# A Swin transformer block on one Trainium2 core: 128 units written out instead of a loop over image pairs, and the score shift placed by four stationary tables per row group

## The chip, the cores and the metric

One core of a Trainium2 chip runs the whole program in one launch. The metric is device time in microseconds (us), from the first instruction of the program to the last. The engines are TensorE (PE in the rows; PEld is its weight load), VectorE (DVE), ScalarE (ACT), GpSimd (POOL) and SyncE (SP), which issues the transfers of images.

## The reference, cut to what matters

The input is 32 images of 56 x 56 positions with 128 channels. The block normalises each position, rolls the image by 3 rows and 3 columns, cuts it into windows of 7 x 7 = 49 positions, and runs attention with 16 heads of 8 channels in each window:

```python
h = jnp.roll(_layernorm(x, norm1_g, norm1_b), shift=(-SS, -SS), axis=(1, 2))
hw = windows(h)                                # (-1, 49, 128)
q, k, v = split(hw @ qkv_w + qkv_b)            # 16 heads of 8 channels
attn = einsum('bhnd,bhmd->bhnm', q * SCALE, k) + bias[None]
attn = softmax(attn + MASK, axis=-1)
ow = einsum('bhnm,bhmd->bhnd', attn, v) @ proj_w + proj_b
x = shortcut + roll_back(ow)
m = gelu(_layernorm(x, norm2_g, norm2_b) @ fc1_w + fc1_b)
return x + m @ fc2_w + fc2_b
```

All data are float32. The softmax takes the largest score of each row away before the exponential.

## The kernel before

The images go through in 16 pairs, and each pair in 8 **units**: a unit is one row of windows of both images, 16 windows, 112 x 7 positions. There are 128 units. A software pipeline runs three of them at once: while the attention of unit n runs, TensorE also makes queries, keys and values of unit n+1 (the front) and the MLP of unit n-2 (the back).

The 16 windows of a unit are four **groups** of four windows (g = 0 to 3), so there are 512 groups. A group's scores stand transposed (keys on the partitions) in the four PSUM banks of S, one bank for each of four row groups of heads (RG = 4, 32 partitions each), and in a bank four windows of 98 columns, 392 in all. A group takes these steps; line numbers are those of the profile.

1. `scores_for_max` (TensorE, L824 and L833): bias and bfloat16 scores, queries on the partitions, for the row maxima alone. L833 is 16 matmuls, one for each window and row group, each with 128 stationary columns, 32 rows and 98 moving columns.
2. `maxima` (VectorE, L615): the negated row maxima, into `mneg`.
3. `turn_maxima` (TensorE, L840): turns them into bank P, 49 columns with 128 combinations of row group, window and head on the partitions.
4. `shift_rows` (VectorE, L623): spreads these 49 columns to 392 by a product with the 0/1 table `spread` of 8 columns (window, head), so that on each partition only the columns of its own window are not zero. It writes the tile `shift` in bfloat16.
5. `scores` (TensorE): L852 adds the shift to all rows of S by the 0/1 table `select`, one matmul of 392 columns for each row group; L857 adds the float32 scores, 16 matmuls of 98 columns in the same row groups, which the trace counts as 32.
6. `biased_scores` (VectorE, L606): adds the position bias and writes `probs`; ScalarE takes the exponential (L517).
7. `weigh_values` (TensorE, L869 and L876, into bank P) for the group before, then `heads_out` (VectorE, L629 and L637): the reciprocal of the sums, and the division, which frees bank P.

S and bank P exist once. Bank P is shared: beside the weighed values it takes the transposes T2a of the back (L793, copied out by ScalarE in L490), the keys Kb of the front (L799), one chunk of the MLP, and the turned maxima. Every use of a bank counts on two semaphores, `bank_full` and `bank_free`.

The order on each engine is written by hand. The first pair is written out with constant counts. The other 15 pairs run in one loop (`nc.Fori`, L1006 on TensorE) whose body is 8 units, on every engine. In the loop the awaited counts depend on the loop's register, so registers are computed between the matmuls. Where a second wait would fall on one instruction, `wait_apart` puts a wait and an increment of a semaphore that nobody reads into the queue ahead of it, in the first pair too:

```python
        def wait_apart(e, signal, value):
            e.wait_ge(signal, value)
            e.sem_inc(passed[e.engine], 1)
```

The loop knows no last unit, so unit 127 also makes a front for a unit that does not exist, and maxima for a group that does not exist.

Of the kernel before, what the change touches and what calls it, by code (L numbers as in the profile page):

```python
# [36 lines left out]
def shape_constants():  # L37
# [29 lines left out]
    select = np.zeros((RG, 32, 2, HALF), np.float32)  # L67
    spread = np.zeros((RG, 32, 4, 2), np.float32)
# [11 lines left out]
    h["select"] = select.reshape(128, 128).astype(bf16)  # L80
    f["spread"] = spread.reshape(128, 8)
# [20 lines left out]
F32_PARTS = (("perm", TOK), ("ident", TOK), ("spread", 8), ("ones", 64), ("mask", 3 * N), ("parts", 4))  # L102
BF16_PARTS = (("both", 128), ("turn", 2 * N), ("select", 128))
# [3 lines left out]
def bank_uses(j):  # L107

    return [("T1a", "G0"), ("T1b", "G1"), ("T2a", "P"), ("T2b", "G0"), ("H0", "P"),
# [5 lines left out]


def bank_plan():


    of_back = {"T2": 2, "Ma": 2, "Mb": 2, "Fa": 2, "Fb": 2, "Pa": 1, "Pb": 1}  # L120

    def lay(uses):
        n, at = dict.fromkeys(("P", "G0", "G1", "G2"), 0), {}
        for key, b in uses:
            at[key + (b,)] = n[b]
            n[b] += 1
        return at, n

    front = [(("front", x), b) for x, b in (("T1a", "G0"), ("T1b", "G1"), ("Qa", "G2"), ("Qb", "P"), ("Ka", "G0"),
                                            ("Kb", "G1"), ("Va", "G2"), ("Vb", "G0"), ("turn", "P"))]  # L130
    every = [((j, x), b) for j in range(UNITS) for x, b in bank_uses(j)]
    first = []
    for (j, x), b in every:
        if j < of_back.get(x[:2], 0):
            continue
        first.append(((j, x), b))
    tail = [(("tail", x), b) for x, b in
            [("H", "P"), ("T2a", "G0"), ("T2b", "G1"), ("Ma0", "G1"), ("Ma1", "G0"), ("Ma2", "G1"), ("Ma3", "G0"),
             ("Pa", "G2"), ("Pb", "P"), ("Mb0", "G1"), ("Mb1", "G0"), ("Mb2", "G1"), ("Mb3", "G0"),
             ("Fa", "G2"), ("Fb", "P"),  # L140
             ("T2a'", "G0"), ("T2b'", "G1"), ("Ma0'", "G1"), ("Ma1'", "G0"), ("Ma2'", "G1"), ("Ma3'", "G0"),
             ("Mb0'", "G1"), ("Mb1'", "G0"), ("Mb2'", "G1"), ("Mb3'", "G0"), ("Fa'", "G2"), ("Fb'", "P")]]
    return [lay(u) for u in (front, first, every, tail)]


def swin_program(nc, x, vectors, table, qkv_w, proj_w, proj_b, fc1_w, fc2_w, fc2_b, k_hot, k_f32, k_bf16, out):
    NP = x.shape[0] // 2
    LAST = NP * UNITS
    (front_at, n_front), (first_at, n_first), (every_at, n_every), (tail_at, n_tail) = bank_plan()

    with ExitStack() as ctx:
# [9 lines left out]
        def views(packed, sizes):  # L161

            at, found = 0, {}
            for n, width in sizes:
# [11 lines left out]
        both, select = h["both"], h["select"]  # L176
# [27 lines left out]
        shift = sb("shift", [128, SLOT], BF16)  # L204
# [33 lines left out]
        passed = {e.engine: sem(f"passed_{n}") for n, e in (("pe", nc.tensor), ("dve", nc.vector), ("pool", nc.gpsimd),  # L238
                                                             ("sp", nc.sync))}
# [4 lines left out]
        def used(p, key, b):  # L244

            if isinstance(p, str) and p == "front":
                return front_at[("front", key, b)]
            if isinstance(p, str):
                return n_front[b] + n_first[b] + (NP - 1) * n_every[b] + tail_at[("tail", key, b)]
            if isinstance(p, int) and p == 0:  # L250
                return n_front[b] + first_at[key + (b,)]
            return p * n_every[b] + (n_front[b] + n_first[b] - n_every[b] + every_at[key + (b,)])

        def place(p, key):

            at = {"front": front_at, "tail": tail_at}.get(p if isinstance(p, str) else "", every_at)
            key = (p, key) if isinstance(p, str) else key
            return next(b for b in BANKS if key + (b,) in at)
# [6 lines left out]
        def wait_full(e, p, key):  # L265
            b = place(p, key)
            e.wait_ge(bank_full[b], used(p, key, b) + 1)
            return BANKS[b], bank_free[b]

        def drained(p, key):  # L270
            b = place(p, key)
            return bank_free[b], used(p, key, b) + 2
# [6 lines left out]
        def total(p, j, per=1):  # L279

            return p * (UNITS * per) + j * per
# [781 lines left out]
```

## Time and profile before

| what | value |
|---|---|
| time, median of 3 runs | 4621.67 us (4618.56 to 4621.8) |
| the profiled execution, its own time | 4625.63 us |
| its span, first to last instruction | 4623.8 us |
| TensorE busy | 4479.5 us (97%) |
| VectorE busy | 3868.0 us (84%) |
| ScalarE busy | 2914.4 us (63%) |
| GpSimd busy | 2342.9 us (51%) |
| mean granted TensorE clock | 0.994 of full speed |

Busy time counts the instructions that compute; register, branch and semaphore instructions are not in it. Ends of matmuls are modelled and overlap the next matmul, so starts tell more than ends there.

### The profile page before, as it was taken

How to read it: one execution, taken by the hardware profiler on the slowest of the kernel's cores; microseconds unless marked ns; L12 is line 12 of the kernel's file. 1: busy time of each engine (PE TensorE's matmuls, PEld its weight loads, DVE VectorE, ACT ScalarE, POOL GpSimd, SP SyncE). 2: the span in 40 equal slices, each digit the busy share in tenths (PEclk: the TensorE clock that was granted, in tenths of full speed). 3: DMA queues.
4: the chain of work that ended last, by engine and by line, in shares of the span. 5: the costliest groups of instructions: out<-in, count | busy, mean ns of one | idle time of the engine just before them, and what ended most of it. 6: DMA issues, size and time to landing. Idle time of an engine off the chain costs nothing. (4 is left out here: it accounts for less than half of the span.)

```text
span 4623.8 us, 219223 instructions
## 1 busy us (share of the span) xinstructions
PE 4479.5 (97%) x94885; PEld 3447.5 (75%) x94885; DVE 3868.0 (84%) x7859; ACT 2914.4 (63%) x3854; POOL 2342.9 (51%) x2329
## 2 busy tenths in 40 slices
PE   5999999999999999999999999999999999999998
PEld 3777777777777777777777777777777777777776
DVE  6888888888888888888888888888888888888886
ACT  3666666666666666666666666666666666666665
POOL 3545544554455455545544554455445545554553
PEclk8999999999999999999999999999999999999999
DMA  1010001000100000000001000000000010001000
GB/s 49 20 27 27 24 26 28 24 24 27 27 24 24 27 27 24 27 25 27 24 26 29 24 24 27 27 24 24 27 28 24 24 28 27 24 26 28 24 24 27
DMA packets 222317, 121.19 MB, mean 26 GB/s; under 512 B 16703, under 2 KB 221039, under 8 KB 221263
## 3 DMA queue, kind: packets, MB, share of 16 engines
q1 hardware_dynamic: 219640, 106.26, 8.2%
q8 instruction: 783, 12.83, 1.2%
q10 hardware_dynamic: 1792, 1.26, 0.1%
q14 instruction: 102, 0.84, 0.1%
HBM read 55.77 MB, written 51.69 MB: 23 GB/s over the span
## 5 line engine op out<-in xcount | busy, mean ns | idle before, releaser
L419 POOL TENSOR_TENSOR rstd<-vareps,minus_half 112x7 f32<-112x7 f32 x258 | 387.3, 1501 | 2183.6 <-DVE vareps L598 2180.4
L422 POOL TENSOR_SCALAR xn<-X,moments,rstd 112x128 f32<-112x128 f32 x1806 | 1405.7, 793 | 54.6 <-POOL rstd L419 54.6
L615 DVE TENSOR_REDUCE mneg<-S 113x32 bf16<-113x1568 f32 x513 | 918.9, 1791 | 348.9 <-PE S L833 344.0
L517 ACT ACTIVATE probs<-probs 113x1568 f32<-113x1568 f32 x512 | 772.9, 1510 | 653.1 <-DVE probs L606 651.6
L606 DVE TENSOR_TENSOR probs<-S,bias 113x1568 f32<-113x1568 f32 (+1 forms) x640 | 924.0, 1460 | 243.5 <-PE S L857 242.7
L899 PE MATMUL G<-w,gT 128*112 128x128 f32 x7120 | 929.1, 280 | 3.5 <-issue 1.7
L899 PEld LDWEIGHTS G<-w,gT 128*112 128x112 f32 x7120 | 820.3, 177 | 30.8 <-issue 1.9
L629 DVE RECIPROCAL inv<-P 128x196 f32<-128x196 f32 x512 | 702.4, 1372 | 1.9 <-PE P L840 1.9
L890 PE MATMUL G<-h2T,w 128*128 128x448 f32 (+1 forms) x1796 | 679.4, 515 | 4.0 <-ACT h2T L490 2.3
L522 ACT ACTIVATE gT<-G,vec 128x448 f32<-128x448 f32 (+1 forms) x898 | 532.8, 593 | 196.1 <-PE G L890 156.8
L876 PEld LDWEIGHTS P<-probs,vb 113*32 113x32 f32 x32768 | 488.3, 110 | 12.7 <-issue 1.2
L857 PE MATMUL S<-qs,ks 32*113 32x98 f32 x16384 | 488.3, 256 | 0.0
L857 PEld LDWEIGHTS S<-qs,ks 32*113 32x113 f32 x16384 | 487.8, 175 | 0.0
L869 PE MATMUL P<-probs,f_pack 113*32 113x196 f32 x8192 | 460.8, 339 | 24.4 <-ACT h2T L490 4.0
L876 PE MATMUL P<-probs,vb 113*32 113x49 f32 x32768 | 478.9, 207 | 1.1 <-issue 1.1
L485 ACT ACTIVATE hT<-G,vec 128x448 f32<-128x448 f32 (+1 forms) x258 | 167.4, 704 | 476.5 <-PE G L793 476.5
L890 PEld LDWEIGHTS G<-h2T,w 128*128 128x128 f32 x1796 | 321.5, 191 | 183.2 <-issue 96.9
L588 DVE BATCH_NORM_STATS2 stats<-X 112x6 f32<-112x128 f32 x1806 | 371.8, 277 | 16.4 <-DMA X<-in_x 16.3
L623 DVE TENSOR_TENSOR shift<-P,f_pack 128x392 bf16<-128x392 f32 x513 | 288.3, 562 | 56.9 <-PE P L840 46.3
L869 PEld LDWEIGHTS P<-probs,f_pack 113*32 113x32 f32 x8192 | 255.4, 109 | 105.1 <-issue 47.5
L498 ACT ACTIVATE qs<-G,part_bias,f_pack 128x392 f32<-128x392 f32 x514 | 307.6, 681 | 11.7 <-PE G L799 6.2
L508 ACT COPY vb<-G 49x512 f32<-49x512 f32 x516 | 298.0, 577 | 6.1
(72 smaller groups left out, 5471.5 us busy)
## 6 DMA issues: line engine op xcount, KB each, us to landing
X<-in_x SPq DMA_DIRECT2D x262, 112.0 KB
out_dram<-X SPq DMA_DIRECT2D x256, 112.0 KB
X<-in_x SPq DMA_DIRECT2D x262, 84.0 KB
out_dram<-X SPq DMA_DIRECT2D x256, 84.0 KB
gT<-k_hot SPq DMA_DIRECT2D x1, 1200.5 KB
w<-in_fc_w ACTq DMA_DIRECT2D x2, 256.0 KB, 6.8
vb<-k_hot SPq DMA_DIRECT2D x1, 384.5 KB
bias_scratch<-probs SPq DMA_DIRECT2D x6, 42.9 KB, 1.8
```

The source lines that it names most:

```text
L419: pool.tensor_tensor(rstd[i][:], vareps[i][:], minus_half[:], ALU.pow).then_inc(rstd_done[i], 1)
L422: last = pool.tensor_scalar(dst[:, t, :], src[:, t, :], moments[i][:, t, 0:1], rstd[i][:, t:t + 1], ALU.subtract, ALU.mult)
L517: nc.scalar.activation(tile, tile, ACT.Exp).then_inc(probs_ready, 1)
L522: nc.scalar.activation(gT[:, c, t:t + n], bank[:, 0:n], ACT.Gelu, bias=bias1[:, c:c + 1]).then_inc(free, 1)
L606: last = dve.tensor_tensor(probs[g % 2][USED, :, cols].rearrange("p r (m c) -> p r m c", m=n), S[USED].rearrange("p (r c) -> p r c", r=RG) ...
L615: dve.tensor_reduce(mneg[USED, 8:136].rearrange("p (r x) -> p r x", r=RG)[:, :, 0:8], S[USED].rearrange("p (r c) -> p r c", r=RG)[:, :, 0: ...
L629: dve.reciprocal(inv[:], PV[:, SUMS]).then_inc(inverted, 1)
L857: last = mm(S[USED, first:first + PAIR].rearrange("p (h q) -> p h q", h=2), ks[rows, i, 4 * g + w, 0:ROWS_USED], qs[rows, i, 4 * g + w].re ...
L869: mm(PV[32 * r:32 * r + 32, SUMS].rearrange("p (w q) -> p w q", w=4), ones[USED, h, :], tiles[:, r, h], start=(h == 0), stop=(h == 1))
L876: mm(PV[32 * r:32 * r + 32, first:first + N], vb[i][USED, 4 * g + w, left:left + 32], tiles[:, r, h, w], start=(h == 0), stop=(h == 1))
L890: mm(bank[:, 0:n], w1[:, c * C:(c + 1) * C], h2T[:, t:t + n], start=True, stop=True).then_inc(full, 1)
L899: last = mm(BANKS[b][0:TOK, i * C:(i + 1) * C], gT[:, c, t:t + TOK], w2[:, c, :], start=(c == 0), stop=(c == 3))
```

## The change

Two things change together.

The loop goes: all 128 units (`for n in range(LAST)`) are written out in every engine's program, with constant counts from one plan of bank uses (`plan[n, x]`). `wait_apart` and its semaphores go; waits stand on the instruction that needs them, and a second one in a wait alone ahead of it. Loads and stores get constant addresses. The front of unit 127, the maxima after the last group and three loads at the end are left out.

The shift is spread over 98 columns (two heads) and no longer over 392. Placing it by window moves into the stationary operand: `select` has four tables per row group, one per window, and 16 matmuls of 98 columns take the place of four of 392. The constants grow by 384 bfloat16 columns and shrink by 6 float32 columns.

```diff
-    select = np.zeros((RG, 32, 2, HALF), np.float32)
-    spread = np.zeros((RG, 32, 4, 2), np.float32)
+    select = np.zeros((RG, 32, 4, 2, HALF), np.float32)
+    spread = np.zeros((RG, 32, 2), np.float32)
...
-        select[:, 8 * p + 2 * w + e, e, :N] = 1
-        spread[:, 8 * p + 2 * w + e, w, p] = 1
+        select[:, 8 * p + 2 * w + e, w, e, :N] = 1
+        spread[:, 8 * p + 2 * w + e, p] = 1
...
-        shift = sb("shift", [128, SLOT], BF16)
+        shift = sb("shift", [128, PAIR], BF16)
...
-        def wait_free(e, p, key):
-            b = place(p, key)
-            e.wait_ge(bank_free[b], used(p, key, b) + 1)
+        def wait_free(e, n, x):
+            b, before = plan[n, x]
+            if before:
+                e.wait_ge(bank_free[b], before)
             return BANKS[b], bank_full[b]
...
-        def wait_apart(e, signal, value):
-            e.wait_ge(signal, value)
-            e.sem_inc(passed[e.engine], 1)
...
             def shift_rows():
-                shape = [128, 8, N]
+                shape = [128, 2, N]
                 return dve.tensor_tensor(shift[:].rearrange("p (a q) -> p a q", q=N),
                                          PV[:, TURNED].unsqueeze(1).to_broadcast(shape),
                                          spread[:].unsqueeze(2).to_broadcast(shape), ALU.mult).then_inc(shift_set, 1)
...
-            def scores(p, j, g):
-                group = total(p, j, 4) + g
-                pe.wait_ge(reduced, group + 1)
-                wait_apart(pe, shift_set, group + 1)
-                i = j % 2
-                for r in range(RG):
-                    rows = slice(32 * r, 32 * r + 32)
-                    mm(S[:, BANK * r:BANK * r + SLOT], select[rows, :], shift[rows, :], start=True, stop=False)
+            def scores(n, g):
+                pe.wait_ge(reduced, GROUPS * n + g + 1)
+                pe.wait_ge(shift_set, GROUPS * n + g + 1)
+                i = n % 2
+                for w in range(4):
+                    for r in range(RG):
+                        rows = slice(32 * r, 32 * r + 32)
+                        first = BANK * r + PAIR * w
+                        mm(S[:, first:first + PAIR], select[rows, w, :], shift[rows, :],
+                           start=(w == 0), stop=False)
...
-            def weigh_values(i, g, groups_done):
-                wait_apart(pe, probs_ready, groups_done)
+            def weigh_values(n, x, group):
+                wait_free(pe, n, x)
+                pe.wait_ge(probs_ready, group + 1)
...
-            for j in range(UNITS):
-                unit(0, j)
-            with nc.Fori(1, NP, engines=engines_of(pe), hint_back_edge=True) as p:
-                for j in range(UNITS):
-                    unit(p, j)
+            for n in range(LAST):
+                front, back = n + 1 < LAST, n >= 2
+                for g in range(GROUPS):
+                    group = GROUPS * n + g
+                    more = group + 1 < GROUPS * LAST
+                    scores(n, g)
...
```

Two places in TensorE's order show it. The first is where the values of the last group of a unit are weighed, in g = 0 of the next unit; before, in the loop's body (the awaited names are semaphores; `free_P` is bank P being free, `probs_ready` the exponentials):

```order
L824 MATMUL S<-bias_max,bf_pack 64x392 [waits scored]
L824 MATMUL S<-bias_max,bf_pack 64x392 x7
L833 MATMUL S<-ks,qs 128x98 x16
L276 REGISTER_ALU
L869 MATMUL P<-probs,f_pack 32x196 [waits free_P,probs_ready]
L869 MATMUL P<-probs,f_pack 32x196 x7
L876 MATMUL P<-probs,vb 32x49 x32
```

and now (L721, L730, L773 and L780 are these lines in the changed file):

```order
L721 MATMUL S<-bias_max,bf_pack 64x392 [waits scored]
L721 MATMUL S<-bias_max,bf_pack 64x392 x7
L730 MATMUL S<-ks,qs 128x98 x16
L773 MATMUL P<-probs,f_pack 32x196 [waits probs_ready,free_P]
L773 MATMUL P<-probs,f_pack 32x196 x7
L780 MATMUL P<-probs,vb 32x49 x32
```

The register computation is gone, the order of the two waits is turned round, and the two increments that came with them (not among the rows) are gone too. The second place is the beginning of g = 1, where the shift is added; before, in the loop's body:

```order
L799 MATMUL G<-hT,wqkv 128x392 [waits free_G2]
L799 MATMUL G<-hT,wqkv 128x392 [waits free_G0]
L852 MATMUL S<-shift,bf_pack 128x392 [waits reduced,shift_set]
L852 MATMUL S<-shift,bf_pack 128x392 x3
L857 MATMUL S<-qs,ks 113x98 x16
L262 REGISTER_ALU
L799 MATMUL P<-hT,wqkv 128x392 [waits free_P]
```

and now (L694, L753 and L759 stand for L799, L852 and L857):

```order
L694 MATMUL G<-hT,wqkv 128x392 [waits free_G2]
L694 MATMUL G<-hT,wqkv 128x392 [waits free_G0]
L753 MATMUL S<-shift,bf_pack 128x98 [waits shift_set,reduced]
L753 MATMUL S<-shift,bf_pack 128x98 x15
L759 MATMUL S<-qs,ks 113x98 x16
L694 MATMUL P<-hT,wqkv 128x392 [waits free_P]
```

Four matmuls have become 16, and the keys Kb that follow the scores still wait for bank P. VectorE's order within a group is the same as before.

## Rows read from the trace of the kernel before

**Rows 1.** The page: span, then busy time of each engine (share of span, instructions).

```profile
span 4623.8 us, 219223 instructions
...
PE 4479.5 (97%) x94885; PEld 3447.5 (75%) x94885; DVE 3868.0 (84%) x7859; ACT 2914.4 (63%) x3854; POOL 2342.9 (51%) x2329
```

**Rows 2.** L852 by window: duration min/median/max, first and last start (units 3-8, 8-120, 17-23).

```profile
L852 PE MATMUL S<-shift,bf_pack x84: 334/336/337, 159.3 to 333.2; 32*128 32x392 bf16 x84
...
L852 PE MATMUL S<-shift,bf_pack x1796: 320/336/365, 333.2 to 4297.7; 32*128 32x392 bf16 x200
...
L852 PE MATMUL S<-shift,bf_pack x100: 334/336/338, 652.5 to 862.7; 32*128 32x392 bf16 x100
```

**Rows 3.** Timeline at a jump of the loop: start, duration, instructions, idle before.

```profile
2028.06 1.11 PE L899 MATMUL G<-w,gT 128*112 128x128 f32 x8
...
2028.26 0.57 DVE L623 TENSOR_TENSOR shift<-P,f_pack 128x392 bf16<-128x392 f32 x1 [0.32 <-PE P L840]
...
2030.82 0.35 PE L852 MATMUL S<-shift,bf_pack 32*128 32x392 bf16 x4 [1.66 <-issue]
```

**Rows 4.** Timeline in the loop, g = 0 of a unit to the beginning of g = 1.

```profile
2066.32 0.35 PE L852 MATMUL S<-shift,bf_pack 32*128 32x392 bf16 x4
...
2066.50 0.94 PE L857 MATMUL S<-qs,ks 32*113 32x98 f32 x32
2067.37 0.43 DVE L637 TENSOR_TENSOR oT<-P,inv 128x98 f32<-128x98 f32 x2
...
2067.37 0.89 PE L793 MATMUL G<-f_pack,xn 112*128 112x112 f32 x7
2067.71 1.78 DVE L606 TENSOR_TENSOR probs<-S,bias 113x1568 f32<-113x1568 f32 x1
...
2069.56 0.72 ACT L490 ACTIVATE h2T<-P,vec 128x448 f32<-128x448 f32 x1 [0.25 <-PE P L793]
...
2069.64 0.53 PE L824 MATMUL S<-bias_max,bf_pack 49*64 49x392 bf16 x8
...
2070.10 0.38 PE L833 MATMUL S<-ks,qs 32*128 32x98 bf16 x16
...
2070.58 0.89 PE L869 MATMUL P<-probs,f_pack 113*32 113x196 f32 x16
...
2073.58 0.55 DVE L623 TENSOR_TENSOR shift<-P,f_pack 128x392 bf16<-128x392 f32 x1
...
2074.69 0.35 PE L852 MATMUL S<-shift,bf_pack 32*128 32x392 bf16 x4
...
2074.87 0.95 PE L857 MATMUL S<-qs,ks 32*113 32x98 f32 x32
2075.45 0.42 DVE L637 TENSOR_TENSOR oT<-P,inv 128x98 f32<-128x98 f32 x2
...
2075.93 0.18 PEld L799 LDWEIGHTS P<-hT,wqkv 128*128 128x128 f32 x1 [0.28 <-DVE oT L637]
```

**Rows 5.** Groups of instructions over the whole run: count, busy us, mean ns of one, idle.

```profile
L615 DVE TENSOR_REDUCE mneg<-S 113x32 bf16<-113x1568 f32 x513 | 918.9, 1791 | 348.9 <-PE S L833 344.0
...
L857 PE MATMUL S<-qs,ks 32*113 32x98 f32 x16384 | 488.3, 256 | 0.0
...
L623 DVE TENSOR_TENSOR shift<-P,f_pack 128x392 bf16<-128x392 f32 x513 | 288.3, 562 | 56.9 <-PE P L840 46.3
...
L637 DVE TENSOR_TENSOR oT<-P,inv 128x98 f32<-128x98 f32 x1024 | 218.6, 255 | 17.5
...
L833 PE MATMUL S<-ks,qs 32*128 32x98 bf16 x8208 | 190.4, 208 | 0.0
...
L833 PEld LDWEIGHTS S<-ks,qs 32*128 32x128 bf16 x8208 | 112.0, 94 | 160.9 <-issue 160.9
```

**Rows 6.** Timeline of TensorE in the first pair's last unit (written out), g = 3.

```profile
329.32 0.38 PE L833 MATMUL S<-ks,qs 32*128 32x98 bf16 x16
329.62 0.90 PE L869 MATMUL P<-probs,f_pack 113*32 113x196 f32 x16
```

**Rows 7.** Timeline of TensorE: the last unit's last group and what follows.

```profile
4575.20 0.53 PE L824 MATMUL S<-bias_max,bf_pack 49*64 49x392 bf16 x8
4575.65 0.37 PE L833 MATMUL S<-ks,qs 32*128 32x98 bf16 x16
...
4581.62 0.89 PE L869 MATMUL P<-probs,f_pack 113*32 113x196 f32 x16 [1.05 <-DVE oT L637]
```

**Rows 8.** Timeline of TensorE inside a unit of the loop, a pause amid one group of matmuls.

```profile
2398.66 0.78 PE L876 MATMUL P<-probs,vb 113*32 113x49 f32 x50
...
2400.54 0.38 PE L876 MATMUL P<-probs,vb 113*32 113x49 f32 x14 [1.11 <-issue]
```

More of the change, by code:

```diff
@@ L99, in shape_constants @@
     return k
-F32_PARTS = (("perm", TOK), ("ident", TOK), ("spread", 8), ("ones", 64), ("mask", 3 * N), ("parts", 4))
-BF16_PARTS = (("both", 128), ("turn", 2 * N), ("select", 128))
+F32_PARTS = (("perm", TOK), ("ident", TOK), ("spread", 2), ("ones", 64), ("mask", 3 * N), ("parts", 4))
+BF16_PARTS = (("both", 128), ("turn", 2 * N), ("select", 512))
 VECTORS = 11
-def bank_uses(j):
-    return [("T1a", "G0"), ("T1b", "G1"), ("T2a", "P"), ("T2b", "G0"), ("H0", "P"),
[5 rows of a table removed]
[L117 to L143, printed above, removed]
@@ L146, in swin_program, with bank_plan @@
+def bank_plan(last):
+    count, plan = {}, {}
+    for n in range(-1, last + 2):
+        for x, b in bank_uses(n, last):
+            plan[n, x] = b, count.get(b, 0)
+            count[b] = count.get(b, 0) + 1
+    return plan
 def swin_program(nc, x, vectors, table, qkv_w, proj_w, proj_b, fc1_w, fc2_w, fc2_b, k_hot, k_f32, k_bf16, out):
@@ L410, in _ @@
+            for i in range(2):
+                sp.wait_ge(y_out[i], 64 * (LAST // 2))
         @block.gpsimd
@@ L562, in _ @@
-            for j in range(UNITS):
-                unit(0, j)
-            with nc.Fori(1, NP, engines=engines_of(act), hint_back_edge=True) as p:
-                for j in range(UNITS):
-                    unit(p, j)
-            for mark in ("", "'"):
-                norm2_out("tail", "T2a" + mark, 0)
-                norm2_out("tail", "T2b" + mark, 1)
+                        hidden(n, f"Mb{c}", c, 1)
+                exponentials(n, 2)
+                exponentials(n, 3)
+                if front:
+                    if n == 0:
+                        act.wait_ge(v_cleared, 2)
+                    v_out(n, "Va", 0)
+                    v_out(n, "Vb", 1)
@@ new lines, in _ @@
+                    biased_scores(n, g)
+                    if g == 0 and n >= 3:
+                        mlp_out(n - 3, 1)
+                    if g == 1 and n >= 1:
+                        residual(n - 1)
+                    if g == 2 and n >= 1:
+                        token_stats(1, n - 1)
+                    if more:
+                        maxima(group + 1)
+                    if g == 0 and n + 2 < LAST:
+                        token_stats(0, n + 2)
+                    if g == 1 and n + 2 < LAST:
+                        token_moments(0, n + 2)
@@ L786, in _, with turn @@
                 last.then_inc(bias_full, 1)
-            def turn(p, keys, src, order, first=0):
-                for half, key in enumerate(keys, first):
-                    bank, full = wait_free(pe, p, key)
+            def turn(n, names, src, order):
+                for x in names:
+                    half = "ab".index(x[2])
+                    bank, full = wait_free(pe, n, x)
                     for i in range(HALVES[half]):
@@ L937, in unit @@
+            scores_for_max(0)
+            turn_maxima(0, -1)
+            wait_drained(-1, "Va", "Vb")
+            for n in range(LAST):
+                front, back = n + 1 < LAST, n >= 2
                 for g in range(GROUPS):
-                    scores(p, j, g)
+                    group = GROUPS * n + g
+                    more = group + 1 < GROUPS * LAST
+                    scores(n, g)
                     if g == 0:
-                        pe.wait_ge(normed[0], total(p, j + 2))
-                        turn(p, ((j, "T1a"), (j, "T1b")), xn1, perm)
-                        if there(p, j - 3):
-                            fc2(p, fb_before(p, j), 1, range(2, 3))
+                        if front:
+                            pe.wait_ge(normed[0], n + 2)
+                            turn(n, ("T1a", "T1b"), xn1, perm)
+                        if n >= 3:
+                            fc2(n - 1, 1, range(2, 3))
```

674 lines of the change are left out of this document (298 added, 376 removed), and 10 rows, old and new, of tables (VECTORS, every).

## The prediction

> **What bounds the kernel now.** I read the page first: TensorE is busy for 97% of the span, VectorE for 84% [rows 1]. Ends of matmuls are modelled, so 97% does not yet say that TensorE never waits. For that I took the starts of one line, L852, as a clock: it runs once in each group, four groups to a unit. In the first pair, which is written out, units 3 to 7 take (333.2 - 159.3)/5 = 34.78 us each. From unit 8 on, in the loop, 112 units take (4297.7 - 333.2)/112 = 35.40 us each, jumps included, and inside one iteration six units take (862.7 - 652.5)/6 = 35.03 us each [rows 2]. The same matmuls in the same order cost 0.62 us more in the loop.
>
> Next the timeline, looking at where TensorE's next start comes later than its own work asks. Three places matter.
>
> At a jump of the loop L852 starts 2.76 us after the last MLP piece, of which 1.66 us are idle [rows 3]. VectorE's shift (L623) had been ready at 2028.83, so this is not a wait for data.
>
> In g = 0, L869 starts 0.30 us after ScalarE's L490 ends (2069.56 + 0.72 = 2070.28 against 2070.58): L490 empties bank P for it [rows 4].
>
> At the beginning of g = 1, the keys Kb (L799) start 1.06 us after the scores L857 do (2074.87 to 2075.93), where the next work follows 0.87 us after L857 when nothing is waited for (2066.50 to 2067.37). The row names VectorE's L637, which ends at 2075.87 and frees bank P [rows 4].
>
> Elsewhere TensorE follows itself. The shift is not waited for either: it ends at 2074.13, and L852 starts at 2074.69, 0.56 us later [rows 4]. So VectorE's time counts only where bank P is handed over.
>
> **The change part by part.** I sum against the profiled execution's own time, 4625.6 us, which is 4.0 us (0.09%) above the median of the runs.
>
> *The loop goes.* Units 8 to 127 then run at the rate of the first pair, which has constant counts and no jump already: 120 x (35.40 - 34.78) = 74 us less. Of this 0.25 us a unit, 30 us in all, is what stands between the matmuls of an iteration (35.03 - 34.78), and the other 44 us are 2.9 us for each of 15 jumps. Bounds: 30 if the jump's pause came back in another form, 74 if nothing does. I take 74, since the pair that is written out is in the same trace.
>
> *The shorter shift.* L623 has 392 columns and takes 562 ns; L637 reads 98 columns of bank P and takes 255 ns [rows 5]. The new shift has 98 columns, so I take 255: 0.31 us less in each group. Where L852 comes next, 0.56 us of slack covers it, and the gain there is nothing. In g = 1 the L637 that Kb waits for stands behind the shift and moves up by 0.31 us, more than the wait of 1.06 - 0.87 = 0.19 us. It vanishes: 127 x 0.19 = 24 us. In g = 0, L606 starts back to back with L637 (2067.71) [rows 4], moves up by up to 0.2 us, and L824 with it. But behind it L869 waits for L490 in any case, so I count nothing.
>
> *Waits without an increment.* At L869 two waits stand one behind the other before, each followed by an increment, and the one for bank P is first. Now the exponentials' wait, which is long satisfied, is first, and L869 itself waits for bank P. With a single wait, Kb starts 0.06 us after L637's end [rows 4]. So of 0.30 us between 0 and 0.24 goes; I take 0.2, near the row with one wait: 126 x 0.2 = 25 us. The first pair has the increments, so this is not in the 74 us.
>
> *Four matmuls become 16.* The columns are the same: 4 x 392 = 16 x 98 = 1568, four row groups at a time. L833 has exactly the new form, 32 rows, 128 stationary and 98 moving columns in bfloat16. Its 16 matmuls are busy for 0.38 us in all and one lasts 0.208 us [rows 5, 6], so the last starts 0.17 us after the first, and sets of four (one for each row group) are 0.055 us apart. Sets of L857 are (0.95 - 0.256)/7 = 0.099 us apart [rows 4, 5]. Before, L857 starts 0.18 us after L852 (2074.69 to 2074.87) [rows 4]. Now it starts 0.17 us plus one more step of 0.055 to 0.099 us after, 0.22 to 0.26. That is 0.04 to 0.08 us more, since L857's first load now has only 98 columns to hide behind, not 392. I take 0.06: 512 x 0.06 = 31 us more, all on TensorE's path. Bounds: nothing, as the columns are the same (0 us), and 0.30 us from L833 to the next line, with a change of shape in it [rows 6] (0.12 more, 61 us).
>
> *The end.* After the last scores, L869 of the tail waits for VectorE's L637 until 4581.62, behind maxima that nobody needs [rows 7]: one L615 takes 1.79 us [rows 5], and its matmuls start at 4575.20 and 4575.65. With the last unit's front, which goes too, I take 6 us less, with ends of 2 (the maxima alone) and 9.
>
> *The rest.* Constants grow by under 0.1 MB at the start, 0 to 2 us; I take 0. GpSimd and ScalarE lose registers and are not waited for.
>
> Sum: 4625.6 - 74 - 24 - 25 + 31 - 6 = 4528 us, and 4524 on the scale of the median. I predict 4525 us, 2.1% less.
>
> **The rivals.** *The waits stay.* If the handovers of bank P are as late as before, for instance because L490 or the scores come later by what was gained, 49 us do not come: 4574. For it speaks that each is a wait for a chain, and that a chain can end elsewhere; against it that L637 has 0.12 us to spare in g = 1, and that L490 hangs on TensorE alone.
>
> *Each load sets the pace.* A load of L833's stationary lasts 94 ns [rows 5]. If a set of four takes as long as its load, the four sets take 0.38 us, 0.20 more than now: 102 us for 31, so 4595. For it speaks that each row group now gets four loads in a row for one; against it the 0.055 us between L833's sets, with the same loads.
>
> The Trainium skill ("TensorE: Matmul & The Clock Gate", LDWEIGHTS) gives a load the time of its stationary columns divided by 1.2 per ns, whatever its rows, which is an estimate of 107 ns for 128 columns. By it the four sets would take 0.43 us, the loss would be 128 us, and the kernel would stand at 4621, no change. The distance between L833's sets, half of that, does not bear it out.
>
> *Loads and matmuls of a row group take turns* (slower). If the next load in a row group waited for the matmul before it and nothing hid it, a set would cost 0.094 + 0.055 = 0.15 us, four 0.60, so 0.42 more in each group: 215 us for 31, and 4709. It decides from 0.25 us more in each group, as 512 x 0.25 eats the other terms' 129 us. For it speaks the four stationary tables in one row group; against it again L833, which has this pattern.
>
> *Pauses in the long program* (slower). In the loop TensorE sometimes stops amid equal matmuls, with 1.11 us idle and nothing named [rows 8]. If the written-out program paused so once a unit, 128 x 1.11 = 142 us would come: 4667. It decides from 0.7 pauses a unit. Against it: the first pair's units at 34.78 us leave no room for one.
>
> *The change does less on VectorE than it says:* if the shift took 562 ns still, only the 24 us of Kb go, 4549, still inside the range.
>
> **How the numbers follow.** The measurement tells 0.2%, about 9 us, from no change. My own sum has 0.64; it runs from 4497 on the profiled scale (no cost of the 16 matmuls) to about 4560 (their upper bound). Better than that, with more waits gone, 0.06. The waits stay, 4570 on the median's scale: 0.10. Loads at their duration, 4591: 0.08. Between the paced loads and the turns, at 0.23 to 0.27 us more in each group, lies no change: 0.03. Taking turns 0.05 and pauses 0.04, both slower. So faster 0.88, same 0.03, slower 0.09. The range 4492 to 4592 holds the sum with its bounds, the waits that stay and the paced loads.
>
> **What the profile after would show.** Units at 34.78 - 0.19 - 0.2 + 4 x 0.06 = 34.6 us throughout, with no step every eight units. A shift of about 255 ns. Kb about 0.87 us after the scores' first start, without VectorE as the one waited for. L869 within 0.1 us of L490's end. The scores starting 0.22 to 0.26 us after the first of 16 shift matmuls. Wrong it would be most of all if that last figure passed 0.4 us, or if idle time without a name stood in TensorE's timeline.

## The result and the profile after

The changed kernel takes 4517.64 us (median of 4 runs, 4516.03 to 4519.61), the kernel before 4621.73 us (4 runs, 4618.56 to 4621.8): a ratio of 0.9777, 95% interval 0.976 to 0.9794. The prediction was 4525 us. The profiled execution took 4516.5 us, 109.1 us less than the one before. Its mean granted TensorE clock is 0.996 of full speed; from unit 2 to unit 127 it is 2.4 GHz throughout, where before three stretches of together 10.2 us, each behind a jump of the loop, have 1.2 GHz.

Line numbers move. The shift's matmuls are L753 (L852 before), the scores L759 (L857), the transposes L688 (L793), queries, keys and values L694 (L799), the scores for the maxima L721 and L730 (L824, L833), the turn of the maxima L740 (L840), the weighing L773 and L780 (L869, L876). On VectorE, the shift is L544 (L623), the division L558 (L637), the biased scores L527 (L606), the maxima L536 (L615). On ScalarE, L413 (L490) copies T2a out.

The page after, to hold against [rows 1]: span, busy times with instructions, and the queue that brings instructions (packets, MB, share of 16 engines).

```profile
span 4514.7 us, 220238 instructions
...
PE 4448.8 (99%) x100922; PEld 3388.4 (75%) x100922; DVE 3714.5 (82%) x7827; ACT 2897.5 (64%) x3840; POOL 2324.7 (51%) x2311
...
q8 instruction: 796, 13.04, 1.2%
```

TensorE has some 6,000 matmuls more, is busy for 31 us less, and its share rises to 99%. The starts of L753 by stretch (count; duration min/median/max in ns; first and last start) answer to [rows 2].

```profile
L753 PE MATMUL S<-shift,bf_pack x3584: 198/202/214, 120.3 to 2049.6; 32*128 32x98 bf16 x200
...
L753 PE MATMUL S<-shift,bf_pack x4432: 202/202/214, 2057.9 to 4445.5; 32*128 32x98 bf16 x193
```

Unit 2 starts at 120.3 and unit 58 at 2057.9: 34.60 us a unit. Unit 127 starts at 4445.3 (its second shift matmuls are at 4445.5), again 34.60. There is no step every eight units any more.

The timeline from g = 0 of a unit to the beginning of g = 1 (start, duration, engine, line, instructions, idle before) answers to [rows 4].

```profile
2057.92 0.35 PE L753 MATMUL S<-shift,bf_pack 32*128 32x98 bf16 x16
...
2058.10 1.00 PE L759 MATMUL S<-qs,ks 32*113 32x98 f32 x32
...
2059.03 0.89 PE L688 MATMUL G<-f_pack,xn 112*128 112x112 f32 x7
...
2060.64 0.55 PE L688 MATMUL P<-f_pack,xn 112*128 112x112 f32 x4
...
2061.11 0.53 PE L721 MATMUL S<-bias_max,bf_pack 49*64 49x392 bf16 x8
2061.22 0.72 ACT L413 ACTIVATE h2T<-P,vec 128x448 f32<-128x448 f32 x1 [0.25 <-PE P L688]
...
2061.57 0.37 PE L730 MATMUL S<-ks,qs 32*128 32x98 bf16 x16
...
2062.00 0.90 PE L773 MATMUL P<-probs,f_pack 113*32 113x196 f32 x16
...
2066.11 0.35 PE L753 MATMUL S<-shift,bf_pack 32*128 32x98 bf16 x16
...
2066.30 1.00 PE L759 MATMUL S<-qs,ks 32*113 32x98 f32 x32
...
2067.23 0.93 PE L694 MATMUL P<-hT,wqkv 128*128 128x392 f32 x2
```

Three things are to be read here. L773 starts 0.06 us after L413 ends (2061.94 to 2062.00); the row before had 0.30. Kb (L694) starts 0.93 us after the scores, and before 1.06. And the scores start 0.18 us after the first shift matmul, as before, but what follows them comes 0.93 us later (2058.10 to 2059.03) and before 0.87.

The groups by form say the same of the whole run (count, busy us, mean ns, idle before and its releaser).

```profile
L759 PE MATMUL S<-qs,ks 32*113 32x98 f32 x16384 | 516.0, 262 | 0.0
...
L753 PE MATMUL S<-shift,bf_pack 32*128 32x98 bf16 x8192 | 181.3, 205 | 4.2 <-DVE shift L544 4.2
L544 DVE TENSOR_TENSOR shift<-P,f_pack 128x98 bf16<-128x98 f32 x512 | 129.2, 252 | 36.1 <-PE P L740 35.9
```

The shift takes 252 ns for 562, L753 almost never waits for it, and a scores matmul lasts 262 ns on average for 256 [rows 5]. What TensorE's idle time ahead of the keys waited for, before (line of the group, then releaser: us, times):

```profile
L799 PE MATMUL P<-hT,wqkv x258: 492/597/862, 41.9 to 4554.6; 128*128 128x392 f32 x129
...
  DVE oT L637: 30.6, 106
```

and after:

```profile
L694 PE MATMUL P<-hT,wqkv x256: 492/597/861, 42.0 to 4420.4; 128*128 128x392 f32 x128
...
  DVE oT L558: 0.6, 2
```

The wait for VectorE in g = 1 is gone. At the end, where [rows 7] showed idle time for maxima that nobody needs, the timeline after has none:

```profile
4470.22 1.00 PE L759 MATMUL S<-qs,ks 32*113 32x98 f32 x32
4471.15 1.13 PE L806 MATMUL G<-w,gT 128*112 128x128 f32 x8
4472.21 0.90 PE L773 MATMUL P<-probs,f_pack 113*32 113x196 f32 x16
```

The 109.1 us split by the starts of the units: from unit 2 to unit 127, 125 units, 95.2 us (35.36 to 34.60 a unit); from unit 127 to the end 9.8 (79.2 to 69.4); units 0 and 1 3.4 (68.5 to 65.1, of it 2.8 in unit 1); ahead of unit 0 0.6.

### The profile page after: what moved, and what is told of

Same layout as the page of the kernel before. It is cut to its first block, busy times and chain, and to the rows that moved or that the text cites. A ratio compares the mean times of both kernels' runs of the same rounds, so it can differ in the third digit from the quotient of the medians.

```text
span 4514.7 us, 220238 instructions
## 1 busy us (share of the span) xinstructions
PE 4448.8 (99%) x100922; PEld 3388.4 (75%) x100922; DVE 3714.5 (82%) x7827; ACT 2897.5 (64%) x3840; POOL 2324.7 (51%) x2311
## 3 DMA queue, kind: packets, MB, share of 16 engines
q8 instruction: 796, 13.04, 1.2%
## 4 chain that ended last, share of the span: by engine, by line
PE 95%; ACT 2%; DVE 1%; DMA 1%; issue 0%; POOL 0%; SPq 0%; DVEq 0%; ACTq 0%; POOLq 0%
PE G L806 19%; PE G L796 14%; PE P L773 9%; PE S L759 9%; PE P L780 8%; PE G L694 6%; PE G L703 6%; PE G L789 4%; PE S L721 4%; PE G L688 4%; PE S L753 3%; PE S L730 3%; PE P L694 2%; PE P L796 2%; ACT h2T L413 2%; PE P L688 1%
## 5 line engine op out<-in xcount | busy, mean ns | idle before, releaser
L536 DVE TENSOR_REDUCE mneg<-S 113x32 bf16<-113x1568 f32 x512 | 917.3, 1792 | 348.3 <-PE S L730 343.0
L527 DVE TENSOR_TENSOR probs<-S,bias 113x1568 f32<-113x1568 f32 (+1 forms) x640 | 924.4, 1461 | 317.9 <-PE S L759 306.0
L759 PE MATMUL S<-qs,ks 32*113 32x98 f32 x16384 | 516.0, 262 | 0.0
L780 PEld LDWEIGHTS P<-probs,vb 113*32 113x32 f32 x32768 | 452.5, 110 | 45.1
L773 PE MATMUL P<-probs,f_pack 113*32 113x196 f32 x8192 | 460.1, 342 | 7.0
L780 PE MATMUL P<-probs,vb 113*32 113x49 f32 x32768 | 459.2, 207 | 0.0
L759 PEld LDWEIGHTS S<-qs,ks 32*113 32x113 f32 x16384 | 451.3, 175 | 0.0
L508 DVE BATCH_NORM_STATS2 stats<-X 112x6 f32<-112x128 f32 x1792 | 369.0, 277 | 16.7 <-DMA X<-in_x 16.6
L694 PE MATMUL G<-hT,wqkv 128*128 128x392 f32 x768 | 296.8, 513 | 1.0 <-ACT hT L408 1.0
L773 PEld LDWEIGHTS P<-probs,f_pack 113*32 113x32 f32 x8192 | 212.8, 108 | 104.4 <-ACT h2T L413 26.4
```

What stands on the lines that cost most here:

```text
L527: last = dve.tensor_tensor(probs[g % 2][USED, :, cols].rearrange("p r (m c) -> p r m c", m=k), S[USED].rearrange("p (r c) -> p r c", r=RG) ...
L536: dve.tensor_reduce(mneg[USED, 8:136].rearrange("p (r x) -> p r x", r=RG)[:, :, 0:8], S[USED].rearrange("p (r c) -> p r c", r=RG)[:, :, 0: ...
L694: mm(bank[:, 0:SLOT], wqkv[:, w * C:(w + 1) * C], hT[:, half * SLOT:(half + 1) * SLOT], start=True, stop=True).then_inc(full, 1)
L759: last = mm(S[USED, first:first + PAIR].rearrange("p (h q) -> p h q", h=2), ks[rows, i, 4 * g + w, 0:ROWS_USED], qs[rows, i, 4 * g + w].re ...
L773: mm(PV[32 * r:32 * r + 32, SUMS].rearrange("p (w q) -> p w q", w=4), ones[USED, h, :], tiles[:, r, h], start=(h == 0), stop=(h == 1))
L780: last = mm(PV[32 * r:32 * r + 32, first:first + N], vb[i][USED, 4 * g + w, left:left + 32], tiles[:, r, h, w], start=(h == 0), stop=(h == 1))
```

## The experiments

All times are medians; ratios are to the kernel before on the same chip. The kernel before takes 4615.88 us beside four of the runs (scores first, 196 columns, T2a ahead, three pairs) and 4621.5 to 4622.2 us beside the others, so two runs are best compared by ratio or by unit. "A unit" is the mean from unit 2 to unit 127 in the run's trace.

### The two halves of the change

**The loop out alone.** All units written out with constant counts, but the shift of 392 columns and its four matmuls kept:

```diff
-        shift = sb("shift", [128, PAIR], BF16)
+        shift = sb("shift", [128, SLOT], BF16)
...
-                for w in range(4):
-                    for r in range(RG):
...
+                for r in range(RG):
+                    rows = slice(32 * r, 32 * r + 32)
+                    mm(S[:, BANK * r:BANK * r + SLOT], select[rows, :], shift[rows, :], start=True, stop=False)
```

> The 128 units written out as in the changed kernel, with the shift as before (spread over 392 columns, four matmuls). Theory (the terms add up): the wait of Kb comes back (+24 us), L824 in g = 0 is held by VectorE again, which leaves the weighing 0.05 us later (+6), and the 16 matmuls' cost goes (0.063 us in each of 512 groups, -32). So 4518 + 24 + 6 - 32 = 4516 us, the same as the changed kernel, with units of 34.58 us. Rival (the gain at the weighing in g = 0 needs the shorter shift): that place stays at 1.32 us from the last transpose, units of 34.78, 4541 us.

Measured: 4533.1 us, ratio 0.9807 [0.9794, 0.982], 34.68 us a unit. Between the two expectations, so both miss. Its timeline shows why, first in g = 0, then at the beginning of g = 1:

```profile
1997.85 0.55 PE L688 MATMUL P<-f_pack,xn 112*128 112x112 f32 x4
...
1998.43 0.72 ACT L413 ACTIVATE h2T<-P,vec 128x448 f32<-128x448 f32 x1 [0.26 <-PE P L688]
...
1999.21 0.89 PE L770 MATMUL P<-probs,f_pack 113*32 113x196 f32 x16
...
2003.49 0.95 PE L756 MATMUL S<-qs,ks 32*113 32x98 f32 x32
2004.71 0.93 PE L694 MATMUL P<-hT,wqkv 128*128 128x392 f32 x2 [0.27 <-DVE oT L558]
```

In g = 0 all of the gain is there: L770 starts 0.06 us after the copy's end, where it was 0.30. But the keys now start 1.22 us after the scores, where it was 1.06: VectorE, whose work is unchanged, does not come earlier with TensorE, so 0.16 of the 0.25 us that the weighing gains turn into a longer wait for it. And that wait belongs to the long shift, not to the loop.

**The shift alone.** The loop kept, the shift of 98 columns and its 16 matmuls taken.

```diff
-                for r in range(RG):
...
+                for w in range(4):
+                    for r in range(RG):
+                        rows = slice(32 * r, 32 * r + 32)
+                        first = BANK * r + PAIR * w
+                        mm(S[:, first:first + PAIR], select[rows, w, :], shift[rows, :],
```

> The loop as before, with the short shift and the 16 matmuls alone. Theory: Kb's wait goes (-24 us), the 16 matmuls cost 32 us, and the weighing in g = 0 gains nothing, since its two increments still stand behind ScalarE's L490. So 4630 us, 0.2% slower than before, with units in an iteration of 35.09 us (35.03 before). Rival (the shorter shift also frees the weighing in g = 0): 0.25 us less in each unit, 4598 us, 0.5% faster.

Measured: 4661.44 us, ratio 1.0082 [1.0068, 1.0096], 31 us above the expected 4630, so both expectations miss. The timeline of TensorE at a jump of the loop:

```profile
615.59 0.36 PE L854 MATMUL S<-shift,bf_pack 32*128 32x98 bf16 x16 [1.97 <-issue]
615.76 1.02 PE L860 MATMUL S<-qs,ks 32*113 32x98 f32 x32
616.71 0.51 PE L793 MATMUL G<-f_pack,xn 112*128 112x112 f32 x3
618.28 1.01 PE L793 MATMUL G<-f_pack,xn 112*128 112x112 f32 x4 [1.06 <-issue]
```

After the jump's pause, which [rows 3] had as well, comes a second one amid seven equal transposes. The line's idle time over the whole run says "issue: 16.1, 14", where before it names no issue at all. Behind the first pair, idle times of at least 0.9 us without a releaser add up to 47.2 us (33 of them), before to 29.0 (16). The price of a jump thus hangs on the code behind it, by 18 us here.

The other 13 us above the expectation go with TensorE's clock. In the last row above four transposes take 1.01 us, where three took 0.51: the granted clock has fallen from 2.4 to 1.2 GHz. In units 2 to 127 of this run it does so behind 11 of the 14 jumps, for 54.6 us in all; before, it did behind three, for 10.2 us. Two first units of an iteration, the first without such a stretch and the second with one (window, its length, busy time and instructions of PE, PEld, DVE, ACT and POOL, then the granted clock, the DMAs' share and GB/s):

```profile
901.20:937.73 36.53, 35.03 (x788) 27.01 (x788) 27.94 (x59) 22.63 (x30) 18.16 (x18) 1.00 0.09 25
1186.17:1224.02 37.85, 36.41 (x788) 28.39 (x789) 27.93 (x59) 22.64 (x30) 18.16 (x18) 0.95 0.09 24
```

The same number of matmuls keeps TensorE busy for 1.4 us longer. Over the 11 units that makes 21.5 us, and before 4 us over three, so some 17 us more, in a profiled execution that is 3 us above the median. The same edit that gains in the written-out program loses in the loop.

**16 matmuls on the long shift.** The loop out, 392 columns from VectorE, and 16 matmuls that each read their 98 columns of it:

```diff
-                        mm(S[:, first:first + PAIR], select[rows, w, :], shift[rows, :],
+                        mm(S[:, first:first + PAIR], select[rows, :], shift[rows, PAIR * w:PAIR * w + PAIR],
```

> As the run with the loop out only (VectorE spreads over 392 columns), but the shift is added by 16 matmuls of 98 columns instead of four of 392. It has the cost of the 16 matmuls without what VectorE saves. Theory: 0.06 us more in each group than with four, 32 us more than the run with the loop out only, about 4548 us, units of 34.83, the loss inside the float32 scores that follow (their first loads). Rival (the extra in the changed kernel's scores came from elsewhere, so 16 cost no more than four): the same time as with the loop out only, 4516.

Measured: 4550.81 us, ratio 0.9844 [0.9831, 0.9858], 34.83 us a unit. That is 17.7 us over the loop out alone, and not 32: in g = 1 the longer scores fall into the keys' wait, which shrinks from 1.22 to 1.14 us after the scores' start. The changed kernel lies 33.2 us below this run. That is what the shorter shift on VectorE brings: 0.23 us a unit, of it 0.21 at the keys (1.14 to 0.93 us).

### The waits ahead of the weighing

**The increments put back**, in the order of before:

```diff
                 wait_free(pe, n, x)
+                pe.sem_inc(passed_pe, 1)
                 pe.wait_ge(probs_ready, group + 1)
+                pe.sem_inc(passed_pe, 1)
```

> The changed kernel, with an increment of a semaphore that nobody reads put back behind each of the two waits ahead of the weighing, bank P's first, as before the change. Theory (the increments delay the weighing in g = 0 behind L490): L869 starts 0.3 us after L490's end again, 0.25 us more in each unit, 4549 us, units of 34.85. Rival (the gain there came from VectorE's earlier L606): 4518 to 4522 us, units of 34.60.

Measured: 4547.91 us, ratio 0.9839 [0.9825, 0.9852], 34.85 us a unit, 0.25 more than the changed kernel. The timeline in g = 0:

```profile
2002.35 0.73 ACT L414 ACTIVATE h2T<-P,vec 128x448 f32<-128x448 f32 x1 [0.25 <-PE P L689]
...
2003.38 0.90 PE L776 MATMUL P<-probs,f_pack 113*32 113x196 f32 x16 [0.30 <-ACT h2T L414]
```

L776 starts 0.30 us after the copy's end (2003.08 to 2003.38), as before the change, and without the increments 0.06. The row names ScalarE's copy as what the 0.30 us waited for. The copy was done; all but 0.06 us is the time of the queue behind it.

**The order alone.** No increments, but bank P's wait first and alone, and the exponentials' wait on the matmul:

```diff
-                wait_free(pe, n, x)
                 pe.wait_ge(probs_ready, group + 1)
+                wait_free(pe, n, x)
```

> The changed kernel with the two waits ahead of the weighing in the order of before: bank P first, in a wait alone, the exponentials' wait on the matmul; no increments. It parts the order of the waits from the increments. Theory (the increments cost the 0.25 us, each waiting in the queue for what is ahead of it): at most 0.08 us more in a unit, 4518 to 4528 us. Rival (a wait that stands alone costs it, as the queue stops before the matmuls are handed on): 0.15 to 0.25 us in each unit, 4537 to 4549 us.

Measured: 4528.96 us, ratio 0.9794 [0.9781, 0.9808], 34.69 us a unit. That is just past the theory's bound and far from the rival's. Of the 0.25 the order of the waits is 0.09, the increments the other 0.16. An increment also keeps its wait an instruction of its own ahead of the matmul; the runs don't part the two. L773 starts 0.15 us after the copy's end:

```profile
2064.44 0.72 ACT L413 ACTIVATE h2T<-P,vec 128x448 f32<-128x448 f32 x1 [0.26 <-PE P L688]
...
2065.31 0.89 PE L773 MATMUL P<-probs,f_pack 113*32 113x196 f32 x16
```

### Where the 16 matmuls cost

**Scores first**, with the shift's matmuls behind them:

```diff
-                pe.wait_ge(shift_set, GROUPS * n + g + 1)
...
+                        mm(S[USED, first:first + PAIR].rearrange("p (h q) -> p h q", h=2),
+                           ks[rows, i, 4 * g + w, 0:ROWS_USED],
...
+                pe.wait_ge(shift_set, GROUPS * n + g + 1)
...
+                        last = mm(S[USED, first:first + PAIR], select[rows, w, 0:ROWS_USED], shift[rows, :],
```

> The changed kernel, with the float32 scores first in each group and the 16 shift matmuls behind them, so that the scores' long loads stand behind the work before and the shift's short loads behind the scores. Theory (the 0.06 us in each group is a first float32 load with only 98 columns to hide behind): the group's stretch goes from 1.117 to 1.06 us, 29 us less, 4489 us, units of 34.37. Rival (a first float32 load shows wherever it stands, after the projection too, or the 16 matmuls cost it themselves): 4513 to 4522 us.

Measured: 4546.27 us, ratio 0.985 [0.9835, 0.9865], 0.7% slower than the changed kernel by the ratios, past the rival too.

```profile
1999.93 1.05 PE L752 MATMUL S<-qs,ks 32*113 32x98 f32 x32
2000.80 0.38 PE L761 MATMUL S<-shift,bf_pack 32*113 32x98 bf16 x16
2001.11 0.89 PE L688 MATMUL G<-f_pack,xn 112*128 112x112 f32 x7
```

The two together take 1.18 us (1999.93 to 2001.11) where the changed kernel has 1.11 (2057.92 to 2059.03). In this run the shift's matmuls also have 113 stationary columns and not 128. The theory that a float32 load is hidden behind any other work ahead of it falls; why this order costs 0.07 us a group more stays open.

**Windows of 196 columns.** Two tables, eight matmuls of 196 columns, a shift of 196:

```diff
-                for w in range(4):
+                for w in range(2):
...
-                        first = BANK * r + PAIR * w
+                        first = BANK * r + 2 * PAIR * w
```

> The changed kernel with the shift spread over 196 columns (two windows), two tables per row group and eight matmuls of 196 columns. Theory (a load hides behind a stream that is long enough): the cost of 0.063 us in each group falls to about 0.02, and VectorE's shift, 0.36 us, still frees Kb in time: 22 us less, 4496 us. Rival (the cost comes with every table beyond the first, or VectorE's 0.1 us is missed): 4513 to 4525 us.

Measured: 4499.07 us, ratio 0.9748 [0.9735, 0.9762], 34.44 us a unit.

```profile
2015.05 0.35 PE L753 MATMUL S<-shift,bf_pack 32*128 32x196 bf16 x8
2015.23 0.96 PE L759 MATMUL S<-qs,ks 32*113 32x98 f32 x32
2016.12 0.89 PE L688 MATMUL G<-f_pack,xn 112*128 112x112 f32 x7
```

The scores' stretch is 0.89 us, not 0.93. VectorE's shift at 0.36 us is nearly short enough for Kb, which comes 0.93 us after the scores in g = 1 (2023.38 to 2024.31). This is the better split between the two engines.

### What still waited

**T2a ahead of the fc2 piece** (a part of the MLP) in g = 0, so that ScalarE's copy is done when the weighing comes:

```diff
-                        if n >= 3:
-                            fc2(n - 1, 1, range(2, 3))
                         if back:
                             pe.wait_ge(normed[1], n - 1)
                             turn(n, ("T2a",), xn2, ident)
+                        if n >= 3:
+                            fc2(n - 1, 1, range(2, 3))
```

> The changed kernel with the transposes T2a ahead of the MLP piece in g = 0, which leaves ScalarE's L490 done 0.88 us earlier. Theory (the 0.13 us that the weighing still waits in g = 0 is L490's): 126 x 0.13 = 16 us less, 4501 us, units of 34.47. Rival (it waits for something else there, or the MLP piece's output is then late on VectorE): 4513 to 4525 us.

Measured: 4501.21 us, ratio 0.9753 [0.974, 0.9766], 34.48 us a unit for the expected 34.47. L773 now comes 0.31 us after L730 in g = 0, where the changed kernel has 0.43 (2061.57 to 2062.00).

**Both edits.**

> The shift over 196 columns and T2a ahead of the MLP piece, both on the changed kernel. Theory (the two gains lie in different places and add up): 18.5 + 16.5 us less than the changed kernel, 4483 us, units of 34.31. Rival (both gains are bounded by VectorE's next handover): 4495 to 4500 us.

Measured: 4493.93 us, ratio 0.9722 [0.9708, 0.9735], 11 us above the theory and 1 us below the rival's range. A unit takes 34.44 us, what the 196 columns alone gave: the gains don't add. In the timeline the keys wait for VectorE again, whose order is fixed:

```profile
2019.92 1.44 DVE L508 BATCH_NORM_STATS2 stats<-X 112x6 f32<-112x128 f32 x7
...
2021.28 0.34 DVE L544 TENSOR_TENSOR shift<-P,f_pack 128x196 bf16<-128x196 f32 x1
...
2022.94 0.43 DVE L558 TENSOR_TENSOR oT<-P,inv 128x98 f32<-128x98 f32 x2
...
2023.42 0.30 PEld L694 LDWEIGHTS P<-hT,wqkv 128*128 128x128 f32 x2 [0.25 <-DVE oT L558]
```

**The statistics moved** (L508, 1.44 us) from g = 0 of a unit to g = 3 of the unit before, one group earlier, on top of both edits:

```diff
+                    if g == 3 and n + 3 < LAST:
+                        token_stats(0, n + 3)
                     if more:
                         maxima(group + 1)
-                    if g == 0 and n + 2 < LAST:
+                    if group == 0:
                         token_stats(0, n + 2)
```

> The version with two windows of 196 columns and T2a ahead of the fc2 piece, and on top of it VectorE's statistics of a later unit (1.44 us) moved out of the first group of the unit, where they stand ahead of the shift of T2a, to the fourth group, where VectorE idles 1.86 us for the scores. Theory: the 0.15 us that the scores of the second group now stand behind Kb in 4493.93 us is VectorE being late from those statistics; without them ahead of it the unit goes from 34.43 to about 34.28 us and the program to 4475 to 4480 us. Rival: VectorE is late in another group instead, since its work of a unit is only moved, and the time stays at 4490 to 4500 us.

Measured: 4479.3 us (5 runs, 4474.65 to 4480.39), ratio 0.9693 [0.968, 0.9706], 34.29 us a unit. The theory holds, and this is the fastest version of the study.

```profile
2010.90 0.36 DVE L544 TENSOR_TENSOR shift<-P,f_pack 128x196 bf16<-128x196 f32 x1 [0.90 <-PE P L742]
...
2012.38 0.96 PE L761 MATMUL S<-qs,ks 32*113 32x98 f32 x32
...
2013.28 0.93 PE L696 MATMUL P<-hT,wqkv 128*128 128x392 f32 x2
```

Now it is VectorE that waits for TensorE (L742) ahead of the shift, and the keys follow the scores after 0.90 us.

### The loop's jumps

**A body of three pairs.** The kernel before, with 24 units in the loop's body and 5 turns for 15.

```diff
-            with nc.Fori(1, NP, engines=engines_of(pe), hint_back_edge=True) as p:
-                for j in range(UNITS):
-                    unit(p, j)
+            with nc.Fori(0, (NP - 1) // 3, engines=engines_of(pe), hint_back_edge=True) as turn3:
+                for k in range(3):
+                    p = turn3 * 3 + (k + 1)
+                    for j in range(UNITS):
+                        unit(p, j)
```

> The kernel before, with a loop body of three pairs (24 units) and five turns instead of one pair and 15 turns. Theory (a jump costs 2.9 us, the rest of an iteration is as before): ten jumps fewer, 29 us less, 4593 us, units within the body at 35.03. Rival (what an iteration loses belongs to its units and not to the jump): 4617 to 4627 us.

Measured: 4611.76 us against 4615.88 on the same chip, ratio 0.9995 [0.9986, 1.0004]: no change, so 29 us for ten jumps fewer did not come. In the traces units 8 to 126 take 35.20 us for 35.39, 22 us less, but the last unit and what follows take 87.0 us for 79.2. The 14 us that this leaves are more than the times show, as the trace of before is of an execution of 4625.63 us. In that last stretch, for example:

```profile
4560.55 0.93 PE L884 MATMUL P<-probs,vb 113*32 113x49 f32 x62
4564.22 0.25 PE L884 MATMUL P<-probs,vb 113*32 113x49 f32 x2 [2.74 <-issue]
```

That pause is 2.7 us of the longer end. Behind it the granted clock falls: it is 0.90 on the mean from unit 127 to the end, before 0.95, and 1003 matmuls are busy there for 70.70 us, before for 67.97. Behind the first pair this run has ten idle times of at least 0.9 us without a releaser, 16.1 us in all: four at its four jumps, three amid equal matmuls and three between two lines. What makes TensorE stop away from the jumps is not settled by the runs; no wait is named, and the changed kernel, which doesn't loop, has no such pause in units 1 to 127.

## Why the prediction was right, and where it was not

**The loop, 74 us: held.** With every unit at the first pair's 34.78 us, 125 units would give 125 x (35.36 - 34.78) = 73 us, and no pause of 0.9 us or more without a releaser is left in units 1 to 127. Some 4 of the 73 us are TensorE's clock, which fell behind three of the jumps. The loop out alone shows it apart, by its span (4623.8 to 4531.3): of 92.5 us, 73 are these, 13 are 125 x (34.78 - 34.68), what the increments leave after the longer wait at the keys, 5 the end and 2 the start. But "2.9 us for each of 15 jumps" is only an average of this loop's code, in which the trace shows the jump's pause 14 times: with the other shift the jumps cost more, and with four jumps the program took no less time.

The Trainium skill ("Runtime: NRT & Kernel Launch", Instruction fetch mechanics) says that a taken branch breaks the sequential fetching of instructions, and that a long program is streamed in blocks whose crossings are mostly hidden. The traces agree as far as they go: 796 instruction packets of together 13.04 MB come in without a pause where nothing jumps, and idle time without a releaser stands behind jumps. What stops TensorE away from the jumps in the body of three pairs stays open.

**Kb's wait, 24 us: held, and worth more than that.** TensorE's idle time for VectorE ahead of it went from 30.6 to 0.6 us. The forecast 0.87 became 0.93, and the 0.06 is the longer scores. By itself the term is a part of the story only: once g = 0 gets 0.25 us shorter, the wait would be 0.35 us and not 0.19. The shift's 0.31 us and the 0.06 us of the longer scores cover that together, which the prediction did not work out.

**The increments, 25 us: held, a little small.** Putting them back, with the order of before, costs 30.3 us, 0.24 us a unit (the upper bound) for the 0.2 taken. Without the shorter shift only 13 us of it stay. The rival in which waits stay because others come later by what was gained is just that case, and it would have come with the loop's half alone.

**VectorE's earlier L606, counted as nothing: held.** L721 follows the last transposes' start after 0.47 us (2060.64 to 2061.11), and L824 did after 0.66 (2068.98 to 2069.64 [rows 4]), so it does come earlier. The transposes of before:

```profile
2068.98 0.55 PE L793 MATMUL P<-f_pack,xn 112*128 112x112 f32 x4
```

But from that start to the weighing it is 1.36 us after (2060.64 to 2062.00), and the run without the shorter shift has the same 1.36 (1997.85 to 1999.21). ScalarE's copy decides there.

**The 16 matmuls, 31 us: the size held, the place did not.** This is the step that missed. Forecast was that the scores start 0.22 to 0.26 us after the first shift matmul. It is 0.18, as before. The cost sits inside the scores, in their first four matmuls (count, duration min/median/max, starts), after:

```profile
L759 PE MATMUL S<-qs,ks x4: 298/298/298, 2058.1 to 2058.1; 32*113 32x98 f32 x4
```

and before:

```profile
L857 PE MATMUL S<-qs,ks x4: 242/243/243, 2066.5 to 2066.5; 32*113 32x98 f32 x4
```

That is 0.055 us for each group, and the stretch to the next line is 0.06 longer: 512 x 0.06 = 31 us. What the prediction named as the reason, a float32 load with only 98 columns to hide behind, fits this and the run with 196 columns (0.89 us for the stretch), but the scores put first, behind other matmuls, got longer too; so the reason is not shown.

**The loads' rivals fell.** The sets of L753 start 54, 44 and 43 ns apart, and a load lasts 91 to 95 ns, so the loads of one row group neither set the pace nor take turns with the matmuls. The Trainium skill ("TensorE: Matmul & The Clock Gate", LDWEIGHTS) would put 107 ns on each load of 128 columns, an estimate, and 0.43 us on four in a row; the scores' start after 0.18 us does not bear that out. Pauses in the written-out program did not come.

**The end, 6 us: about right, with luck on top. The start, 0 us: too small.** On the profiled scale some 11 us came beyond the sum: 4.0 before unit 2, 3.8 at the end, the rest in the units. At the end 9.8 came (the bound was 9), but not all of it is the change. From the start of unit 127 on, the mean granted clock is 0.95 before and 0.98 after. At 0.95, in the run with 16 matmuls on the long shift, the end takes 72.5 us, 6.7 less than before. At 0.93, with the increments back, it takes 73.7, and its 944 matmuls are busy for 63.18 us, which take 59.07 after. So some 3 of the 9.8 us are the clock of one execution.

Of the 4.0 us before unit 2, unit 1 has 2.8, and they belong to the shorter shift. Unit 1 takes 33.8 to 33.9 us in the three kernels with the long shift (before, the loop out alone, 16 matmuls on the long shift), 31.2 us after and 31.3 with the shift alone. Which wait gets shorter there was not tried.

## What to carry to other kernels

What is gained ahead of a wait returns in that wait unless the engine waited for gets shorter too, so edits on two engines that hand over one bank are costed together: here 0.16 of the 0.25 us that the loop's half gained in g = 0 came back at the keys, until VectorE's shift was shorter too. A jump has no price of its own: the shift alone lost 40 us in the loop, in longer pauses and in the lower clock behind them, where it gained 15 in the written-out program. A row that names who released a wait also holds the queue instructions that come behind the release. And when slack is down to tenths of a microsecond, the order on the engine that hands over is worth as much as its work: moving 1.44 us of VectorE's statistics one group ahead gave 14.6 us.

## What the runs showed that was not expected

- A stream of bfloat16 matmuls of 98 columns ahead of float32 matmuls lengthens the first of these by 0.055 us, and one of 196 or 392 columns hardly or not: the stretch is 0.93, 0.89 and 0.87 us. The scores' loads last 175 ns with 98 as with 392 columns ahead.
- Writing out 128 units costs nothing that the trace shows: the loop out alone executes 207,950 instructions for 219,223 and brings 748 instruction packets for 783; with the 16 matmuls it is 220,238 and 796.
- Two increments of a semaphore that nobody reads and the order of two satisfied or nearly satisfied waits cost 0.25 us on TensorE's queue, 0.7% of this kernel's unit.
- In a loop, pauses of 1 to 2.7 us appear amid equal matmuls, at places that shift with the code. Behind some of a loop's pauses the granted TensorE clock falls from 2.4 to 1.2 GHz; with the 16 matmuls in the loop that cost 21.5 us of TensorE's time, and written out nothing from unit 2 to unit 127.
